# Ternary feed-forward stage: weight loads issued in the stage before, roundings moved between engines, one operand read from PSUM

## The chip, the core and the metric

The kernel runs on one core of a Trainium2 chip. Its engines are TensorE (PE in the profile), VectorE (DVE), ScalarE (ACT), GpSimd (POOL) and SyncE (SP), which issues the DMAs here. The metric is the device time of one launch in microseconds, the median of several runs.

## What is computed

A two-layer block on x of 16 sequences by 128 steps by 256 features: attention, a recurrence over time, a ternary feed-forward, a state-space layer, a long convolution and a mixture of experts, each with a layer norm before it and a residual around it. The change is in the ternary feed-forward:

```python
def act_quant(x):
    scale = 127.0 / jnp.clip(jnp.max(jnp.abs(x), axis=-1, keepdims=True), 1e-05)
    return jnp.clip(jnp.round(x * scale), -128.0, 127.0) / scale
def weight_quant(w):
    scale = 1.0 / jnp.clip(jnp.mean(jnp.abs(w)), 1e-05)
    return jnp.clip(jnp.round(w * scale), -1.0, 1.0) / scale
def bitlinear158(x, w, b):
    return jnp.einsum('bsd,od->bso', act_quant(rms_norm(x)), weight_quant(w)) + b
h = jax.nn.gelu(jax.nn.silu(bitlinear158(x, w1, b1)), approximate=False)
return bitlinear158(layer_norm(h, ln_g, ln_b), w2, b2)
```

Here w1 is 1024 by 256, w2 256 by 1024. The mean of a weight's absolute values must be known before it can be rounded to -1, 0 or 1.

## The kernel before

Every stage is a function that lays out its tiles in SBUF and PSUM and writes one program per engine in a block; the engines meet at a barrier at the end of a block. Within a block each engine works in the order in which its program is written, and waits on semaphores. x lies in SBUF throughout as X, 16 tiles of 128 steps by 256; a group is four tiles.

`stage_wkv` is the recurrence. Its SyncE program issues two small loads (L611, L612), for which ScalarE waits before its first exponential. `stage_ternary_ffn` has two blocks.

The preparing block (from L894): SyncE loads w1, w2 and four rows (L901 to L904). ScalarE sums the absolute values of both weights (L911, L914), then makes the distances of each group from its means (L918), then copies w1 turned out of PSUM (L922). TensorE turns the recurrence's result back in groups (L930), with the matmul that adds up the sums (L937) after the second group, and turns the rounded w1 (L943). VectorE per group adds to X (L954) and takes means and variances (L958 to L963), which is `update`; `farthest` is the largest distance of a group (L969). Between them it makes the scale (L975, L976) and rounds w1 in three passes (L978 to L980). Rounding is the addition of ROUND, 1.5 times 2 to the 23rd, and its subtraction.

The second block: GpSimd rounds w2 in three passes and adds the bias b2 to X. VectorE rounds x, TensorE multiplies by w1, ScalarE applies Silu, and copies w2 turned (L1191); then Gelu (L1185) for all 16 tiles with VectorE's statistics behind it (L1055). Normalising: ScalarE centres a tile (L1200), GpSimd multiplies by the gain (L1115), VectorE adds the shift B (L1067) and takes the largest absolute value (L1069), ScalarE sums the squares (L1206), three tiles behind. Last loop: `quantise2` on VectorE widens a tile (times its factor, plus ROUND, L1085) and rounds it to bf16 (L1088); TensorE turns it (L1141), ScalarE keeps the turned tile (L1222), TensorE multiplies by w2 (L1149), VectorE adds to X (L1092). Tiles take two buffers in turn, even and odd. These loops are written with `tiles`, which makes a loop of the hardware over pairs of tiles.

## Time and profile before

| | us |
|---|---|
| median of 3 runs | 1787.42 (1785.15 to 1790.16) |
| the profiled execution | 1790.3 |
| its span, first to last instruction | 1788.5 |
| TensorE busy in it | 1407.7 (79%) |
| VectorE busy | 1065.7 (60%) |
| ScalarE busy | 727.7 (41%) |
| GpSimd busy | 715.4 (40%) |

The difference between execution and span, 1.8 us, lies around the instructions. Busy shares are means over stages of very different kinds: TensorE is nearly full in attention and experts, and idle for long stretches of the feed-forward stage. What an operation costs must be read in its own stretch.

### The profile page before, as it was taken

The numbers are of one execution on the slowest core, as the hardware profiler recorded it, in microseconds if no ns is written. First come the engines' busy times: TensorE is split into PE (matmuls) and PEld (weight loads), VectorE is DVE, ScalarE is ACT, GpSimd is POOL, SyncE is SP. The second block draws the span as 40 slices with busy tenths as digits, with TensorE's granted clock in tenths as the row PEclk, the third lists the DMA queues.
The fourth block names the chain that finished last, engine by engine and source line by source line (L and its number), as shares of the span: only waits on it lengthen the run. The fifth ranks groups of instructions, "written<-read, shape, count | busy, mean of one in ns | idle before, by whom it ended". The sixth has DMA issues, their size and how long they took to land. (4 is left out here: it accounts for less than half of the span.)

```text
span 1788.5 us, 21475 instructions
## 1 busy us (share of the span) xinstructions
PE 1407.7 (79%) x6823; PEld 1059.8 (59%) x6824; DVE 1065.7 (60%) x1531; ACT 727.7 (41%) x1605; POOL 715.4 (40%) x623
## 2 busy tenths in 40 slices
PE   4999999999994553304768888859169999999997
PEld 3889888888984231103422333249147888888886
DVE  5444444444444778889479999778964333333333
ACT  3344444444444553764465454325034332323321
POOL 2332333233211323282066665478833444434332
PEclk8999999999996875757789999889569999999999
DMA  6212011010000020000000000010020101010001
GB/s 197 63 48 48 1 48 47 17 30 0 0 0 0 0 86 0 0 0 0 14 0 1 0 1 0 1 48 1 29 68 1 48 1 48 1 48 0 0 0 47
DMA packets 38216, 42.17 MB, mean 24 GB/s; under 512 B 4880, under 2 KB 34496, under 8 KB 38016
## 3 DMA queue, kind: packets, MB, share of 16 engines
q1 hardware_dynamic: 38144, 41.30, 8.0%
q8 instruction: 34, 0.56, 0.1%
q14 instruction: 38, 0.31, 0.1%
HBM read 39.19 MB, written 2.10 MB: 23 GB/s over the span
## 5 line engine op out<-in xcount | busy, mean ns | idle before, releaser
L2009 POOL TENSOR_TENSOR moe_hidden_rest<-moe_hidden,moe_hidden_head 128x512 fp32r<-128x512 f32 x100 | 129.5, 1295 | 279.4 <-ACT moe_hidden_head L1950 279.4
L360 POOL TENSOR_TENSOR attn_probs<-attn_probs,attn_inverse_sums 128x512 f32<-128x512 f32 x64 | 66.6, 1041 | 352.7 <-DVE attn_inverse_sums L514 352.7
L2123 DVE TENSOR_TENSOR moe_scaled<-moe_silu,moe_value_bank 128x512 f32<-128x512 f32 x88 | 60.5, 687 | 238.0 <-PE moe_value_bank L1849 235.3
L1508 POOL TENSOR_TENSOR s_u<-s_dx,s_b_rows 128x1024 f32<-128x1024 f32 x64 | 151.4, 2368 | 88.9 <-ACT s_b_rows L1479 84.8
L1974 ACT ACTIVATE moe_silu<-moe_gate_bank 128x512 f32<-128x512 f32 x100 | 59.8, 598 | 303.0 <-PE moe_gate_bank L1849 303.0
L1536 DVE TENSOR_TENSOR_SCAN s_h<-s_decay,s_u 128x1024 f32<-128x1024 f32 x64 | 146.1, 2283 | 8.1 <-ACT s_decay L1488 8.0
L1437 PE MATMUL s_y_bank<-s_hc,all_ident 128*128 128x512 f32 x256 | 135.9, 656 | 2.5 <-ACT s_y L1469 1.4
L558 ACT ACTIVATE attn_probs<-attn_s_bank,attn_neg_max 128x128 f32<-128x128 f32 x256 | 90.5, 366 | 66.9 <-DVE attn_neg_max L507 66.9
L531 ACT ACTIVATE attn_probs_turned<-attn_t_bank 128x512 f32<-128x512 f32 x64 | 38.2, 597 | 164.7 <-PE attn_t_bank L398 164.7
L500 DVE TENSOR_SCALAR attn_keys<-attn_k_bank,attn_bk 128x512 f32<-128x512 f32 x64 | 48.0, 751 | 73.7 <-PE attn_k_bank L379 73.7
L1488 ACT ACTIVATE s_decay<-s_delta,s_a 128x508 f32<-128x508 f32 x128 | 82.4, 680 | 6.6 <-DVE s_h L1536 6.6
L1141 PE MATMUL ffn_turn_bank<-all_identb,ffn_q 128*128 128x128 bf16 x128 | 11.3, 237 | 93.6 <-DVE ffn_q L1088 93.5
L507 DVE TENSOR_REDUCE attn_neg_max<-attn_s_bank 128x4 f32<-128x512 f32 x64 | 44.2, 691 | 65.9 <-PE attn_s_bank L444 64.2
L421 PE MATMUL attn_v_bank<-attn_weight_head,attn_xh 128*128 128x256 f32 x256 | 78.3, 306 | 5.0 <-PEq L69 5.0
L1543 DVE TENSOR_TENSOR s_hc<-s_h,s_c_bank 128x1024 f32<-128x1024 f32 x64 | 78.1, 1221 | 6.3 <-DVE s_h L1536 3.5
L1847 PE MATMUL moe_gate_bank<-moe_xh,moe_weight_head 128*128 128x512 f32 x200 | 79.5, 397 | 1.6 <-issue 1.6
L1847 PE MATMUL moe_y_bank<-moe_hidden_head,moe_weight_head 128*128 128x512 f32 x200 | 79.1, 395 | 1.3 <-POOL moe_hidden_rest L2009 0.8
L1848 PE MATMUL moe_gate_bank<-moe_xh,moe_weight_rest 128*128 128x512 f32 x200 | 79.4, 397 | 0.0
L1479 ACT ACTIVATE s_b_rows<-s_b_bank 128x512 f32<-128x512 f32 x64 | 38.2, 596 | 101.0 <-PE s_b_bank L1421 101.0
L1849 PE MATMUL moe_y_bank<-moe_hidden_rest,moe_weight_head 128*128 128x512 f32 x200 | 78.8, 394 | 0.0
L1848 PE MATMUL moe_y_bank<-moe_hidden_head,moe_weight_rest 128*128 128x512 f32 x200 | 78.8, 394 | 0.0
L1437 PEld LDWEIGHTS s_y_bank<-s_hc,all_ident 128*128 128x128 f32 x256 | 45.8, 199 | 55.2 <-issue 50.9
(333 smaller groups left out, 4199.4 us busy)
## 6 DMA issues: line engine op xcount, KB each, us to landing
moe_raw<-in_moe_gate SPq DMA_DIRECT2D x5, 640.0 KB, 4.1
moe_raw<-in_moe_value SPq DMA_DIRECT2D x5, 640.0 KB, 5.3
moe_raw<-in_moe_down SPq DMA_DIRECT2D x5, 640.0 KB, 7.4
all_x<-in_x SPq DMA_DIRECT2D x4, 512.0 KB, 5.6
all_y<-in_ctx SPq DMA_DIRECT2D x1, 2048.0 KB, 12.5
attn_codes<-in_L_attn_wq_codes SPq DMA_DIRECT2D x8, 256.0 KB, 2.6
attn_scales<-in_L_attn_wq_scales SPq DMA_DIRECT2D x32, 64.0 KB, 3.2
attn_codes<-in_L_attn_wk_codes SPq DMA_DIRECT2D x8, 256.0 KB, 3.8
```

What stands on the lines that cost most here:

```text
L360: nc.gpsimd.tensor_tensor(PR[:, j, :, :], PR[:, j, :, :], RS[:, j, :].unsqueeze(2).to_broadcast([P, GB, T]), ALU.mult).then_inc(probs_made, 1)
L421: nc.tensor.matmul(v_bank[:, k * PW:(k + 1) * PW], XH[:, c, b, :], WH[:, w, 4 + c, :], start=c == 0, stop=False)
L558: last = nc.scalar.activation(PR[:, j, b, :], s_bank[:, b * T:(b + 1) * T], ACT.Exp, bias=NM[:, j, b:b + 1], accum_out=SM[:, j, b:b + 1])
L1437: last = nc.tensor.matmul(y_bank[:, c, :], ident[:, :], hc[:, n % 2, c, :], start=n == 0, stop=n == STATES - 1)
L1488: last = nc.scalar.activation(decay[k % 2][:, c, :].rearrange("p (b t) -> p b t", b=GB)[:, :, 1:T], delta[:, c, GB * g:GB * g + GB, 1:T], ...
L1508: nc.gpsimd.tensor_tensor(u[:, n % RING, :, :].rearrange("p c (b t) -> p c b t", b=GB), dx[:, :, GB * g:GB * g + GB, :], b_rows[:, k % (2 ...
L1536: nc.vector.tensor_tensor_scan(h[:, n % 2, :, :].rearrange("p c t -> p (c t)"), decay[k % 2][:, :, :].rearrange("p c t -> p (c t)"), u[:, ...
L1543: nc.vector.tensor_tensor(hc[:, n % 2, :, :], h[:, n % 2, :, :], c_bank[:, :].unsqueeze(1).to_broadcast([P, CH, GT]), ALU.mult).then_inc(w ...
L1847: nc.tensor.matmul(out, a_head, b_head, start=first, stop=False)
L1848: nc.tensor.matmul(out, a_rest, b_head, start=False, stop=False)
L1849: return nc.tensor.matmul(out, a_head, b_rest, start=False, stop=last)
L2009: nc.gpsimd.tensor_tensor(HL[:, r, :], hidden[:, r, :], HH[:, r, :].bitcast(F32), ALU.subtract).then_inc(hl_made, 1)
```

## The change

The loads of w1, w2 and the four rows are issued by SyncE in `stage_wkv`'s block, behind its own two; the tiles they fill are laid out before that stage. TensorE's matmul for the sums stands after the first group. w1 is rounded by ScalarE in two passes: times the scale plus ROUND, then Sign of that minus ROUND. VectorE makes the scale after the first group, and takes the reductions later. The shift is copied to a PSUM tensor (z_bank[0], unused by then) and the addition reads it there. In the last loop ScalarE widens the odd tiles, and VectorE's and ScalarE's loops are written out.

```diff
@@ stage_wkv, SyncE
                 sp.dma_start(first[:, :], time_first).then_inc(in_, 16)
+                ahead(sp)
@@ stage_ternary_ffn
+        def ahead_sync(sp):
+            sp.dma_start(W1[:, :, :], w1.rearrange("(o p) d -> p o d", p=P)).then_inc(in1, 16)
+            sp.dma_start(W2[:, :, :], w2.rearrange("(o p) h -> p o h", p=P)).then_inc(in2, 16)
+            for to, row in ((B1, b1), (B2, b2), (G, ln_g), (B, ln_b)):
+                sp.dma_start(to[:, :], row.partition_broadcast(P)).then_inc(in_rows, 16)
+            sp.wait_ge(in_rows, 64)
+
+        before(ahead_sync)
...
-            @block.sync
-            def _(sp):
-                sp.dma_start(W1[:, :, :], w1.rearrange("(o p) d -> p o d", p=P)).then_inc(in1, 16)
...
+                act.wait_ge(scaled, 1)
+                act.wait_ge(ends, 2)
+                nc.scalar.activation(W1[:, :, :], W1[:, :, :], ACT.Identity, bias=up[:, :],
+                                     scale=scale[:, 0:1]).then_inc(w1_wide, 1)
+                act.wait_ge(w1_wide, 1)
+                nc.scalar.activation(Q1[:, :, :], W1[:, :, :], ACT.Sign, bias=down_[:, :]).then_inc(ternary, 1)
...
                 turn_back(0)
-                turn_back(1)
                 pe.wait_ge(sized, 2)
                 nc.tensor.matmul(sum_bank[:, :], ones[:, :], size[:, :], start=True, stop=True).then_inc(turned, 1)
+                turn_back(1)
...
                 update(0)
-                update(1)
-                farthest(0)
                 dve.wait_ge(turned, 1)
                 step(nc.vector.tensor_scalar(unit[:, :], sum_bank[:, :], 1.0 / COUNT, 1e-5, ALU.mult, ALU.max))
                 nc.vector.reciprocal(scale[:, :], unit[:, :]).then_inc(scaled, 1)
-                dve.wait_ge(scaled, 1)
-                step(nc.vector.tensor_scalar(W1[:, :, :], W1[:, :, :], scale[:, 0:1], ROUND, ALU.mult, ALU.add))
-                step(nc.vector.tensor_scalar(W1[:, :, :], W1[:, :, :], ROUND, 1.0, ALU.subtract, ALU.min))
-                nc.vector.tensor_scalar(Q1[:, :, :], W1[:, :, :], -1.0, None, ALU.max).then_inc(ternary, 1)
+                update(1)
                 update(2)
-                farthest(1)
+                farthest(0)
                 update(3)
-                farthest(2)
-                farthest(3)
+                for g in range(1, NG):
+                    farthest(g)
...
-                    nc.vector.tensor_tensor(HB[:, n, :], HB[:, n, :], B[:, :], ALU.add).then_inc(h_normed, 1)
+                    nc.vector.tensor_tensor(HB[:, n, :], HB[:, n, :], z_bank[0][:, :], ALU.add).then_inc(h_normed, 1)
...
+                    if r == 0:
+                        nc.vector.tensor_scalar(wide[:, 0, :], HB[:, n, :], fac2[:, n:n + 1], ROUND,
+                                                ALU.mult, ALU.add).then_inc(widened, 1)
+                        dve.wait_ge(widened, n // 2 + 1)
+                    else:
+                        dve.wait_ge(widened_odd, n // 2 + 1)
+                    nc.vector.tensor_scalar(q2[:, r, :], wide[:, r, :], ROUND, None, ALU.subtract).then_inc(rounded2, 1)
...
                 act.wait_ge(silu_done, NB)
+                nc.scalar.activation(z_bank[0][:, :], B[:, :], ACT.Copy).then_inc(shift_kept, 1)
                 tiles(act, gelu)
...
-                tiles(act, keep2)
+
+                def widen(n):
+                    wait(act, rounded2, n - 1)
+                    nc.scalar.activation(wide[:, 1, :], HB[:, n, :], ACT.Identity, bias=up[:, :],
+                                         scale=fac2[:, n:n + 1]).then_inc(widened_odd, 1)
+
+                act.wait_ge(measured, 2 + NB)
+                widen(1)
+                for n in range(NB):
+                    keep2(n, n % 2)
+                    if n % 2 and n + 2 < NB:
+                        widen(n + 2)
```

VectorE's order in the preparing block, from the means of the second group on, before (ffn_low are the negated means, ffn_w the weight w1, ffn_size the largest distances):

```order
L969 TENSOR_REDUCE ffn_size<-ffn_hidden 128x4
L975 TENSOR_SCALAR ffn_unit<-ffn_sum_bank 128x2
L976 RECIPROCAL ffn_scale<-ffn_unit 128x2
L978 TENSOR_SCALAR ffn_w<-ffn_w,ffn_scale 128x2048
L979 TENSOR_SCALAR ffn_w<-ffn_w 128x2048
L980 TENSOR_SCALAR ffn_w_ternary<-ffn_w 128x2048
L954 TENSOR_TENSOR all_x<-all_x,ffn_back 128x1024
```

and now, from the end of the first group on:

```order
L974 TENSOR_SCALAR ffn_low<-ffn_mv 128x4
L986 TENSOR_SCALAR ffn_unit<-ffn_sum_bank 128x2
L987 RECIPROCAL ffn_scale<-ffn_unit 128x2
L965 TENSOR_TENSOR all_x<-all_x,ffn_back 128x1024
L969 BN_STATS ffn_st<-all_x 128x6 x4
L972 BN_AGGR ffn_mv<-ffn_st 128x2 x4
L974 TENSOR_SCALAR ffn_low<-ffn_mv 128x4
```

The scale moved ahead of the second group, and the three passes over w1 are gone from VectorE. They stand on ScalarE's queue, ahead of the distances (ffn_hidden made from all_x):

```order
L916 ACTIVATE ffn_hidden,ffn_size<-ffn_w 128x2048
L919 ACTIVATE ffn_hidden,ffn_size<-ffn_w 128x2048
L922 ACTIVATE ffn_w<-ffn_w,ffn_round_up,ffn_scale 128x2048
L925 ACTIVATE ffn_w_ternary<-ffn_w,ffn_round_down 128x2048
L929 ACTIVATE ffn_hidden<-all_x,ffn_low 128x256 x16
L933 ACTIVATE ffn_w_turned<-ffn_w_bank 128x1024 x2
```

Every distance of ScalarE now waits behind the rounding of w1. In the last loop ScalarE's queue begins so (ffn_q_turned are the kept tiles, ffn_wide the widened ones):

```order
L1233 ACTIVATE ffn_root<-ffn_ssq,all_eps 128x16
L1243 ACTIVATE ffn_wide<-ffn_hidden,ffn_round_up,ffn_fac 128x1024
L1238 ACTIVATE ffn_q_turned<-ffn_turn_bank 128x1024 x2
L1243 ACTIVATE ffn_wide<-ffn_hidden,ffn_round_up,ffn_fac 128x1024
L1238 ACTIVATE ffn_q_turned<-ffn_turn_bank 128x1024 x2
```

where before it held the copies alone. A widening stands between the copy of an odd tile and that of the next even one.

## Rows read from the trace of the kernel before

**Rows 1.** Stretches: us, busy PE, PEld, DVE, ACT, POOL, granted clock, DMA
```profile
655.40:684.80 29.40, 9.45 (x50) 8.57 (x50) 21.06 (x49) 12.43 (x22) 0.00 (x0) 0.56 0.37 130
...
763.90:822.80 58.90, 0.00 (x0) 0.00 (x0) 52.63 (x40) 36.92 (x49) 50.79 (x16) 0.50 0.00 0
822.80:857.40 34.60, 26.04 (x256) 19.99 (x256) 29.60 (x48) 16.37 (x16) 0.00 (x0) 0.91 0.00 0
```

**Rows 2.** Order of time, preparing block: start, us, engine, line, operation [idle before]
```profile
655.44 3.45 PE L930 MATMUL ffn_back<-all_ident,all_y 128*128 128x128 f32 x16 [2.82 <-PEq L69]
...
657.41 1.22 DVE L954 TENSOR_TENSOR all_x<-all_x,ffn_back 128x1024 f32<-128x1024 f32 x1 [3.05 <-PE ffn_back L930]
...
660.60 1.21 DVE L954 TENSOR_TENSOR all_x<-all_x,ffn_back 128x1024 f32<-128x1024 f32 x1
...
662.20 1.91 ACT L911 ACTIVATE ffn_hidden<-ffn_w 128x2048 f32<-128x2048 f32 x1 [10.01 <-DMA ffn_w<-in_L_ffn_w]
...
666.55 0.19 ACT L914 ACTIVATION_READ_ACCUMULATOR ffn_hidden<-ffn_w 128x1 f32 x1
666.64 3.29 ACT L918 ACTIVATE ffn_hidden<-all_x,ffn_low 128x256 f32<-128x256 f32 x8
...
666.78 0.59 PE L937 MATMUL ffn_sum_bank<-ffn_size,all_ones 128*128 128x2 f32 x2 [7.89 <-ACT ffn_hidden L914]
...
669.89 1.29 DVE L978 TENSOR_SCALAR ffn_w<-ffn_w,ffn_scale 128x2048 f32<-128x2048 f32 x1
...
682.83 1.91 ACT L922 ACTIVATE ffn_w_turned<-ffn_w_bank 128x1024 bf16<-128x1024 bf16 x2
682.96 1.22 DVE L969 TENSOR_REDUCE ffn_size<-ffn_hidden 128x4 f32<-128x1024 f32 x1 [0.65 <-ACT ffn_hidden L918]
```

**Rows 3.** Order of time, the statistics behind Gelu
```profile
742.67 19.09 DVE L1055 BATCH_NORM_STATS2 ffn_hst<-ffn_hidden 128x6 f32<-128x512 f32 x32 [5.32 <-ACT ffn_hidden L1185]
```

**Rows 4.** Normalising: two lines' durations (ns min/median/max), then order of time
```profile
L1115 POOL TENSOR_TENSOR ffn_hidden<-ffn_hidden,ffn_gain x16: 2344/3334/3348, 765.3 to 812.7; 128x1024 f32<-128x1024 f32 x16
...
L1067 DVE TENSOR_TENSOR ffn_hidden<-ffn_hidden,ffn_shift x16: 1214/2024/3349, 767.7 to 818.4; 128x1024 f32 x14, 128x1024 f32<-128x1024 f32 x2
...
772.09 1.23 ACT L1200 ACTIVATE ffn_hidden<-ffn_hidden,ffn_shift_by_mean,ffn_hrstd 128x1024 f32<-128x1024 f32 x1
...
774.33 1.22 DVE L1069 TENSOR_REDUCE ffn_size<-ffn_hidden 128x1 f32<-128x1024 f32 x1
774.39 1.06 ACT L1206 ACTIVATE ffn_square<-ffn_hidden 128x1024 f32<-128x1024 f32 x1 [1.07 <-DVE ffn_hidden L1067]
```

**Rows 5.** State-space stage: two lines' durations, ns min/median/max, first and last start
```profile
L1508 POOL TENSOR_TENSOR s_u<-s_dx,s_b_rows x64: 2337/2355/2662, 912.9 to 1148.0; 128x1024 f32<-128x1024 f32 x64
...
L1543 DVE TENSOR_TENSOR s_hc<-s_h,s_c_bank x64: 1220/1220/1222, 919.3 to 1154.9; 128x1024 f32<-128x1024 f32 x64
```

**Rows 6.** Order of time, last loop: its first transposes, and one pair of tiles
```profile
824.42 1.01 PE L1141 MATMUL ffn_turn_bank<-all_identb,ffn_q 128*128 128x128 bf16 x8 [87.50 <-DVE ffn_q L1088]
...
838.43 0.62 PE L1141 MATMUL ffn_turn_bank<-all_identb,ffn_q 128*128 128x128 bf16 x8 [0.21 <-DVE ffn_q L1088]
...
838.89 1.04 PE L1149 MATMUL ffn_y_bank<-ffn_w_turned,ffn_q_turned 128*128 128x256 bf16 x8
839.00 0.75 DVE L1085 TENSOR_SCALAR ffn_wide<-ffn_hidden,ffn_fac 128x1024 f32 x1
839.09 1.02 ACT L1222 ACTIVATE ffn_q_turned<-ffn_turn_bank 128x1024 bf16<-128x1024 bf16 x1 [0.69 <-PE ffn_turn_bank L1141]
839.79 0.69 DVE L1088 TENSOR_SCALAR ffn_q<-ffn_wide 128x1024 bf16<-128x1024 f32 x1
...
842.89 0.75 DVE L1085 TENSOR_SCALAR ffn_wide<-ffn_hidden,ffn_fac 128x1024 f32 x1
```

**Rows 7.** Order of time, start of the recurrence
```profile
563.66 0.20 ACT L665 ACTIVATE wkv_rate<-wkv_rate 128x2 f32<-128x2 f32 x1 [2.31 <-DMA wkv_first<-in_L_xattn_time_first]
...
564.41 0.13 DVE L820 COPY wkv_step_w<-wkv_rate 128x2 f32<-128x2 f32 x1
```

More of the change, by code:

```diff
@@ L566, in _, with stage_wkv @@
                 head_of_heads(LAST - 1, 1)
-def stage_wkv(nc, time_decay, time_first, X, CT, YT, ident, eps):
+def stage_wkv(nc, time_decay, time_first, X, CT, YT, ident, eps, ahead):
     CHUNKS = NG * CH
@@ L847, in _, with stage_ternary_ffn @@
                         divide(k - 1)
-def stage_ternary_ffn(nc, w1, b1, ln_g, ln_b, w2, b2, X, YT, ident, identb, eps, ones):
+def stage_ternary_ffn(nc, w1, b1, ln_g, ln_b, w2, b2, X, YT, ident, identb, eps, ones, before):
     H = 1024
@@ L875, in stage_ternary_ffn @@
         qT = s.sb("q_turned", [P, 2, CH, T], BF16)
-        wide, square = s.sb("wide", [P, H]), s.sb("square", [P, H])
+        wide, square = s.sb("wide", [P, 2, H]), s.sb("square", [P, H])
         shift = s.sb("shift_by_mean", [P, NB])
@@ L891, in stage_ternary_ffn @@
             "y_turned", "y_added", "w2_ternary", "w2_turned", "w2_kept", "scaled", "shift_made", "centred", "gained"))
+        ends, w1_wide, shift_kept, widened_odd = (s.sem(n) for n in ("ends", "w1_wide", "shift_kept", "widened_odd"))
         with ExitStack() as banks, nc.Block() as block:
@@ L1018, in _ @@
                 step = Chain(dve, step_done)
-                step.n = 1 + 2
+                step.n = 1
                 var = mv[:, :, 1]
@@ L1084, in quantise2 @@
                     wait(dve, rounded2, n)
-                    nc.vector.tensor_scalar(wide[:, :], HB[:, n, :], fac2[:, bass.ds(n, 1)], ROUND,
-                                            ALU.mult, ALU.add).then_inc(widened, 1)
-                    dve.wait_ge(widened, n + 1)
-                    nc.vector.tensor_scalar(q2[:, r, :], wide[:, :], ROUND, None, ALU.subtract).then_inc(rounded2, 1)
+                    if r == 0:
[5 more added lines that the diff above has]
+                    nc.vector.tensor_scalar(q2[:, r, :], wide[:, r, :], ROUND, None, ALU.subtract).then_inc(rounded2, 1)
                 def add(n, r):
                     dve.wait_ge(y_made, n + 1)
-                    nc.vector.scalar_tensor_tensor(X[:, n, :], y_bank[r][:, :], dq2[:, bass.ds(n, 1)], X[:, n, :],
+                    nc.vector.scalar_tensor_tensor(X[:, n, :], y_bank[r][:, :], dq2[:, n:n + 1], X[:, n, :],
                                                    ALU.mult, ALU.add).then_inc(y_kept, 1)
-                tiles(dve, leading(quantise2, add))
-                add(NB - 2, 0)
-                add(NB - 1, 1)
+                for n in range(NB + 2):
+                    if n < NB:
+                        quantise2(n, n % 2)
+                    if n >= 2:
+                        add(n - 2, n % 2)
             @block.gpsimd
@@ L2167, in build @@
                                 before=begin)
-            stage_wkv(nc, a["L0_xattn_time_decay"], a["L0_xattn_time_first"], X, CT, YT, ident, eps)
             stage_ternary_ffn(nc, *(a[f"L0_ffn_{n}"] for n in ("w1", "b1", "ln_g", "ln_b", "w2", "b2")),
-                              X, YT, ident, identb, eps, ones)
+                              X, YT, ident, identb, eps, ones,
+                              before=lambda ahead: stage_wkv(nc, a["L0_xattn_time_decay"], a["L0_xattn_time_first"],
+                                                             X, CT, YT, ident, eps, ahead))
             with ExitStack() as part:
```

18 lines of the change are left out of this document (10 added, 8 removed).

## Prediction

> **What bounds the kernel now.** One core runs the stages one after another with barriers between them, so what a stage gains the kernel gains, if nothing later depends on when it starts. I read the table by stages first [rows 1]: the feed-forward stage takes 655.4 to 857.4 us, 202 of 1788.5, and in the stretches that the change touches no engine is busy all the time. In the preparing block (655.4 to 684.8) VectorE is busy 21.06 of 29.40 us. In the normalising stretch (763.9 to 822.8) VectorE is busy 52.63 and GpSimd 50.79 of 58.90: both are nearly full, with one elementwise operation of GpSimd and two of VectorE per tile. In the last loop (822.8 to 857.4) VectorE leads with 29.60 of 34.60. I then read the order of time in each for what is waited for.
>
> Preparing block [rows 2]: ScalarE sat 10.01 us until the first weight had landed, and took its absolute sums from 662.20 to 666.74; TensorE's two matmuls for the sum began at 666.78, so the scale came only after that. VectorE then spent three passes on w1 from 669.89 (the first 1.29 long), and the block ended with its last reduction (682.96 + 1.22) and ScalarE's two copies (682.83 + 1.91 = 684.74).
>
> Normalising [rows 4]: GpSimd's multiplication takes 2344 ns at its shortest and 3334 in the median; VectorE's addition of the shift 1214 and 2024. The shortest of each are those with nothing beside them: the first tile of GpSimd (from 765.3) and the last addition (at 818.4). The two stretch each other: 2.34 us of GpSimd plus 1.0 us is the 3.3 us rhythm of this stretch. Where GpSimd runs the same 128x1024 operation beside VectorE operations that read one input from PSUM, the state-space stage, nothing is stretched: 2355 ns median for GpSimd, 1220 for VectorE, 64 times each [rows 5].
>
> Last loop [rows 6]: a pair of tiles takes 842.89 - 839.00 = 3.89 us. VectorE does two widenings (0.75), two roundings (0.69) and two additions to X in it and doesn't wait in between.
>
> **Part 1, the preparing block.** Removed: the wait for the weights, and three VectorE passes (3.7 us together). Added: two ScalarE passes over w1. ScalarE starts when TensorE does, about 655.45, and the two sums take 1.91 + 0.19 each with their accumulator reads: 659.5, and 0.59 for the matmuls, 660.1 [rows 2]. VectorE's chain of one group takes 660.60 - 657.41 = 3.19 us, so group 0 is done at 660.6, the scale (two operations of 0.2) at 661.1. The sum now stands ahead of the second group's transposes: they begin at about 659.95 and take half of the 3.45 us that 16 took, so VectorE gets group 1 at 661.75, 0.65 late. From there VectorE runs without a gap: three groups (9.57) and four reductions (1.14 each as they follow one another, the last 1.22), 675.97. ScalarE's rounding of w1 has no row; 128x2048 without pointers is 1.91, and twice the 1.23 of a 128x1024 pass with two pointers would be 2.46; the pointers add 0.17 there, 1.23 against the squares' 1.06 [rows 4], and I take 1.91 + 0.17 = 2.1. Two such passes end at 665.4. Group 0's distances (half of the 3.29 that eight took, 1.7) are made at 667.1, and VectorE asks for them at 668.2: 1.1 us of cover, and if it is gone the block ends later by what is over. ScalarE's last distances come 1.7 after group 3's means (672.5), then two copies of 1.91 together: 676.1. So the block ends at 676.1 instead of 684.74: **-8.6**. It can't fall under -9.4 (group 1 not late) nor over -6.5 (each pass 1 us longer than I take it).
>
> The loads move to the front of the recurrence. Six transfers queue behind the two small ones there; the second of those landed at 563.66 by ScalarE's wait, and VectorE took the exponential's result at 564.41 [rows 7]. ScalarE was done at 563.87, 0.54 us ahead. Being issued first they should land first: 0. If they shared the engines with the large ones and landed 8 us after issue as those did, it would be up to +4.4. SyncE's wait for all rows then has the 90 us of the recurrence as cover.
>
> **Part 2, one copy added.** The shift is copied to PSUM between ScalarE's weight copies and the first Gelu. ScalarE is on the path there: VectorE waits 5.32 us for the first Gelu and then sets the pace itself for 19.09 us [rows 3]. A 128x1024 copy from PSUM is 1.02 [rows 6] and one to it should be the same, so **+1.0** (0.9 to 1.1).
>
> **Part 3, the addition from PSUM.** GpSimd then takes 2.34 per tile, VectorE 1.21 + 1.22 and some 0.07 us between them, 2.5 with the loop's jump; ScalarE 1.06 + 0.19 + 1.23 less what overlaps, 2.3. VectorE becomes the bound. Before: from the first addition (767.7) to the end of the last reduction (818.4 + 1.21 + 1.22 and the gap, 821.0), 53.3 us [rows 4]. After: 15 x 2.5 + 2.5 = 40.0. **-13.3**; at most -14.3 (2.44 per tile), at least -11.7 (2.6). The ring over three tiles, square, centre, gain, addition, is 1.06 + 1.23 + 2.34 + 1.21 and four handovers, 6.1, so 2.0 per tile, and doesn't bind.
>
> The Trainium skill (SBUF — State Buffer, Who interferes with whom) says that a VectorE operation with two SBUF inputs and a GpSimd one that reads SBUF exclude each other entirely, and that one SBUF input leaves GpSimd alone. By full exclusion a tile would take 2.34 + 1.21 = 3.55; the trace has 3.3, so some fixed part overlaps. The sum would not change by it, since what is left after the change is VectorE's own 2.5.
>
> **Part 4, the last loop.** Even tiles keep VectorE's widening; odd ones get ScalarE's, which takes 1.23 where VectorE's took 0.75. VectorE's pair falls to 3.89 - 0.79 = 3.1, less what the loop's jumps took; TensorE's is 2 x (0.46 + 1.04) = 3.0, ScalarE's 2 x 0.93 + 1.14 = 3.0 (operations that follow at once overlap by 0.09). But one ring is longer: ScalarE's queue has the keeping copy of odd tile n, then the widening of n + 2; then come VectorE's rounding, TensorE's turning and the copy of n + 2. That is 0.93 + 1.23 + 0.69 + 0.62 and three handovers of 0.06 = **3.65** per pair [rows 6], against 3.89. The first pair saves one widening (0.7), the other six 0.24 each: **-2.1**. Ends: 0 if each handover costs 0.14, and -6.0 (0.7 + 6 x 0.89) if the 3.0 of the engines were reached.
>
> The Trainium skill (ScalarE: Activation LUTs, Rules for kernel authors) gives additions and multiplications to VectorE, not ScalarE. The rows agree on one operation, 0.75 against 1.23. By that rule part 4 would be 0 or a loss and the sum 2.1 smaller; the ring decides, and it is rival B.
>
> **Sum.** -8.6 + 1.0 - 13.3 - 2.1 = -23.0. The profiled execution took 1790.3 with 1788.5 of span; it would take 1767.3. The median of the runs is 1787.4, so I forecast **1764.4**. Runs of one kernel differ here by 0.3% (1785.15 to 1790.16), so under 5.4 us nothing can be told from no change.
>
> **Rivals.**
> A: the pair's rhythm is the engines', not the ring's: -6.0 in part 4, 1760.5. For it: TensorE and ScalarE have 3.0 of work only. Against: the order in ScalarE's queue is fixed.
> B: the ring costs more than before. TensorE starts this loop at its lower clock (0.50 granted in the stretch before, 1.2 GHz), where eight transposes took 1.01 and not 0.62 [rows 6]; if that lasted, the ring is 4.05, and part 4 is +0.3: 1766.8.
> C: the two small loads wait for the large: +4.4, 1768.8.
> D: GpSimd is held back although the addition reads PSUM: part 3 is 0, and the kernel takes 1777.7. Against it stand 64 undisturbed pairs [rows 5]; for it only that there the operations don't always begin together.
> E, the other side: reading the shift from PSUM is slow in this loop, since 16 additions in a row read the same two banks. The point from which it decides is an addition of 1.21 + (13.3 + 9.7)/16 = 2.65 us; at 3.0 the kernel takes 16 x 0.35 = 5.6 us more than before, 1793. The 1220 ns of the 64 multiplications that read a PSUM operand speak against it.
> F: the load is not what ScalarE waited for, and it starts late all the same (a barrier that I misread): part 1 keeps only the three passes, -3.7, and the kernel takes 1769.3.
>
> **Chances.** Forecast 0.66, A 0.08, B 0.10, C 0.04, D 0.04, E 0.02, F 0.06. The range has the ends of the terms that I hold for likely (-6.0 and +0.3 in part 4, 2 us either way for the median of three runs) and reaches to C and F: 1759 to 1769.5. Faster by over 0.3%: all but E and the worst of D, 0.97; within 0.3%: 0.01; slower: 0.02.
>
> **What would show it.** In the profile after: ScalarE's first pass starting within 0.2 us of TensorE's first transposes; a block of 20.7 us instead of 29.4; GpSimd's multiplication at 2.34 us median and the addition at 1.21 to 1.28; VectorE without idle between tiles there; 3.65 us between the odd roundings of the last loop. Wrong it would be if GpSimd's median stayed over 3 us, if VectorE waited for ScalarE's distances in the first block, if table loads were added, or if later stages moved.

## The result and the profile after

| | before | after |
|---|---|---|
| median of 4 runs | 1788.70 (1785.15 to 1790.16) | 1771.50 (1769.80 to 1771.85) |
| ratio | | 0.9901, 95% interval 0.9884 to 0.9919 |
| the profiled execution | 1790.3 | 1769.8 |
| its span | 1788.5 | 1768.0 |

The change makes the kernel 17.2 us faster by the medians, 20.5 by the two profiled spans. Forecast were 1764.4 and a range of 1759 to 1769.5: the direction was right, the gain was 6 to 7 us too large, and the median lies 2.0 us above the range. One remark on the numbers below: some executions of most kernels, the one before too, take about 15 us more, which in the two of them that were profiled lies in an unchanged stage (last section); where a median holds several of them, that of the other executions, called undisturbed, is given beside it.

I cut the traces at the same events (starts of the recurrence, the preparing block, the second block, the first quantising and so on). The gain and what is missing separate at once:

| stretch, us | before | after |
|---|---|---|
| start to recurrence (attention) | 560.1 | 563.5 |
| recurrence | 95.3 | 95.7 |
| preparing block | 29.6 | 21.0 |
| second block to first quantising | 16.0 | 16.1 |
| quantising and Silu | 36.4 | 34.8 |
| to the first Gelu | 4.2 | 5.1 |
| Gelu and its statistics | 22.4 | 22.4 |
| normalising | 56.9 | 43.3 |
| last loop, to its last addition | 35.9 | 34.1 |
| all later stages | 931.7 | 932.0 |

The table by stretches of the changed kernel (us, busy PE, PEld, DVE, ACT, POOL, granted clock, DMA):

```profile
659.20:680.20 21.00, 8.93 (x50) 7.98 (x50) 17.32 (x48) 16.39 (x25) 0.00 (x0) 0.58 0.01 1
680.20:696.30 16.10, 0.40 (x2) 0.13 (x2) 13.71 (x14) 1.99 (x4) 14.47 (x3) 0.50 0.00 1
696.30:731.20 34.90, 23.95 (x110) 8.59 (x110) 28.77 (x45) 21.73 (x33) 5.84 (x1) 0.90 0.00 0
758.60:801.90 43.30, 0.00 (x0) 0.00 (x0) 37.55 (x32) 36.60 (x49) 37.16 (x16) 0.50 0.00 0
801.90:836.40 34.50, 25.48 (x256) 19.59 (x256) 24.60 (x47) 25.39 (x25) 0.00 (x0) 0.89 0.00 1
```

The first, fourth and fifth lines answer to [rows 1]. In the preparing block ScalarE is now as busy as VectorE (16.39 against 17.32 of 21.0). In normalising DVE fell from 52.63 to 37.55 and POOL from 50.79 to 37.16, though the additions, reductions and multiplications are the same in number (the window before also reached over eight small operations of VectorE behind them, under 2 us): they no longer stretch each other.

Order of time in the preparing block, against [rows 2]:

```profile
659.23 1.91 ACT L916 ACTIVATE ffn_hidden<-ffn_w 128x2048 f32<-128x2048 f32 x1 [3.22 <-PEq L69]
659.25 1.94 PE L941 MATMUL ffn_back<-all_ident,all_y 128*128 128x128 f32 x8 [2.82 <-PEq L69]
...
663.18 0.59 PE L947 MATMUL ffn_sum_bank<-ffn_size,all_ones 128*128 128x2 f32 x2 [1.99 <-ACT ffn_hidden L919]
...
663.62 5.36 PE L941 MATMUL ffn_back<-all_ident,all_y 128*128 128x128 f32 x24
...
664.80 2.10 ACT L922 ACTIVATE ffn_w<-ffn_w,ffn_round_up,ffn_scale 128x2048 f32<-128x2048 f32 x1 [1.68 <-DVE ffn_scale L987]
665.61 1.22 DVE L965 TENSOR_TENSOR all_x<-all_x,ffn_back 128x1024 f32<-128x1024 f32 x1 [0.84 <-PE ffn_back L941]
...
666.93 2.00 ACT L925 ACTIVATE ffn_w_ternary<-ffn_w,ffn_round_down 128x2048 bf16<-128x2048 f32 x1
...
668.84 4.97 ACT L929 ACTIVATE ffn_hidden<-all_x,ffn_low 128x256 f32<-128x256 f32 x12
...
676.28 3.46 DVE L980 TENSOR_REDUCE ffn_size<-ffn_hidden 128x4 f32<-128x1024 f32 x3
676.41 1.70 ACT L929 ACTIVATE ffn_hidden<-all_x,ffn_low 128x256 f32<-128x256 f32 x4 [2.60 <-DVE ffn_low L974]
678.02 1.91 ACT L933 ACTIVATE ffn_w_turned<-ffn_w_bank 128x1024 bf16<-128x1024 bf16 x2
```

ScalarE's first sum starts 0.02 us ahead of TensorE's first transposes, the sum of the sums stands after eight of them (663.18), and the second group's addition starts 6.4 us into the block, where the forecast had 6.35. The two passes over w1 take 2.10 and 2.00 (forecast 2.1 each), and the chain that ends the block is VectorE's means of group 3, ScalarE's distances (676.41, 2.60 idle before) and its two copies.

Durations in normalising, ns min/median/max, GpSimd's multiplication and then VectorE's addition, against [rows 4]:

```profile
L1130 POOL TENSOR_TENSOR ffn_hidden<-ffn_hidden,ffn_gain x16: 2347/2355/2369, 759.9 to 794.7; 128x1024 f32<-128x1024 f32 x16
```

```profile
L1075 DVE TENSOR_TENSOR ffn_hidden<-ffn_hidden,ffn_z_bank x16: 1209/1209/1222, 762.4 to 799.4; 128x1024 f32 x14, 128x1024 f32<-128x1024 f32 x2
```

3334 ns became 2355 and 2024 became 1209. The state-space stage had shown 2355 and 1220 [rows 5]: GpSimd's to the nanosecond, VectorE's within 1%.

One pair of tiles in the last loop, against [rows 6]:

```profile
822.08 0.74 DVE L1096 TENSOR_SCALAR ffn_wide<-ffn_hidden,ffn_fac 128x1024 f32<-128x1024 f32 x1
...
823.46 1.23 ACT L1243 ACTIVATE ffn_wide<-ffn_hidden,ffn_round_up,ffn_fac 128x1024 f32<-128x1024 f32 x1
...
824.60 1.01 ACT L1238 ACTIVATE ffn_q_turned<-ffn_turn_bank 128x1024 bf16<-128x1024 bf16 x1
824.83 0.69 DVE L1101 TENSOR_SCALAR ffn_q<-ffn_wide 128x1024 bf16<-128x1024 f32 x1 [0.89 <-ACT ffn_wide L1243]
...
825.83 0.74 DVE L1096 TENSOR_SCALAR ffn_wide<-ffn_hidden,ffn_fac 128x1024 f32<-128x1024 f32 x1
```

This pair takes 825.83 - 822.08 = 3.75 us; the last five pairs take 3.69 in the mean (3.59 to 3.75). VectorE now waits 0.89 for ScalarE's widened tile, and that started when the copy ahead of it in ScalarE's queue was done (823.46): the forecast's ring, 0.10 longer than forecast.

What is missing is in attention, which the change doesn't touch: the recurrence starts 3.4 us later. SyncE's issues there, in order of time, in the changed kernel and one line of the kernel before:

```profile
12.00 1.88 SPq L291 DMA_DIRECT2D attn_scales<-in_L_attn_wk_scales  x4
...
14.39 4.56 SPq L291 DMA_DIRECT2D attn_scales<-in_L_attn_wv_scales  x4
```

```profile
14.80 1.88 SPq L291 DMA_DIRECT2D attn_scales<-in_L_attn_wv_scales  x4
```

The same four issues take 4.56 us instead of 1.88 and end 2.3 us later (18.95 against 16.68). A second set of weights and scales follows, and GpSimd's first multiplication that waits for it starts 3.5 us later, before and after:

```profile
50.69 0.72 POOL L305 TENSOR_TENSOR attn_codes<-attn_codes,attn_scales 128x256 f32<-128x256 f32 x1 [15.58 <-DMA attn_scales<-in_L_attn_wo_scales]
```

```profile
54.20 0.73 POOL L305 TENSOR_TENSOR attn_codes<-attn_codes,attn_scales 128x256 f32<-128x256 f32 x1 [17.67 <-DMA attn_scales<-in_L_attn_wo_scales]
```

Behind it in GpSimd's queue stands the first operation on the probabilities, and TensorE, which turns them, waits 6.68 us for that instead of 4.14. From there to the start of the recurrence the two kernels run alike. The experiments had to say whether the late start was chance or belongs to the change.

### The profile page after: what moved, and what is told of

Its sections match the earlier page's. It is cut to its first block and busy times, and to the rows that moved or that the text cites. A ratio compares the mean times of both kernels' runs of the same rounds, so it can differ in the third digit from the quotient of the medians.

```text
span 1768.0 us, 21395 instructions
## 1 busy us (share of the span) xinstructions
PE 1403.2 (79%) x6824; PEld 1057.5 (60%) x6824; DVE 1040.9 (59%) x1522; ACT 741.9 (42%) x1616; POOL 702.1 (40%) x623
## 5 line engine op out<-in xcount | busy, mean ns | idle before, releaser
L1876 PE MATMUL moe_gate_bank<-moe_xl,moe_weight_head 128*128 128x512 f32 x200 | 78.3, 392 | 0.0
```

The lines of the kernel that those rows point to most:

```text
L1876: return nc.tensor.matmul(out, a_head, b_rest, start=False, stop=last)
```

## Experiments

All ran beside the kernel before. "Start" is the start of the recurrence, "issue" the duration of that third group of scale loads; both come from the one execution of each run that was profiled.

**e1, the changed kernel again.**

> The changed kernel once more. The stage itself became 24.7 us shorter in the first profile (655.41 to 857.30 before, 659.22 to 836.45 after), but the recurrence began 3.5 us later (563.54 against 560.06), in code that the change does not touch. Theory 1, chance: the first weight loads of attention land at different times from run to run, so that the start of the recurrence moves by some us in either kernel; then this profile has it anywhere between 559 and 565, and the median gain goes towards 23 us. Theory 2, the changed program delays the start by itself: the recurrence begins at 563 or later again, and the gain stays at 17 to 20 us.

Median 1777.64 of 12, ratio 0.9935 (0.9905 to 0.9965); the six undisturbed runs 1770.3, against 1788.5 of the kernel before. Start 561.6, issue 4.03. The stretches behind the start agree with the first profile to 0.9 us.

**e2, part 1 alone.** From the changed kernel, parts 2 to 4 undone:

```diff
-HB[:, n, :], HB[:, n, :], z_bank[0][:, :], ALU.add)
+HB[:, n, :], HB[:, n, :], B[:, :], ALU.add)
-    nc.scalar.activation(z_bank[0][:, :], B[:, :], ACT.Copy).then_inc(shift_kept, 1)
...
+    tiles(dve, leading(quantise2, add))
```

> The kernel before with the preparing block's part alone: loads in the recurrence, w1 rounded by ScalarE, the scale after the first group. Both theories: the block takes 21.0 us instead of 29.6, 8.6 less, and the last two parts stay as before (57.0 us for normalising, 36.4 for the last loop). Theory 1: the kernel gains 8 to 9 us and the recurrence begins where chance puts it. Theory 2, if the moved loads are the cause: the gain is 3 to 6 us and the recurrence begins at 563 or later. If the prefetch merely moves the wait, the recurrence itself grows (95.4 us before) by more than 1.

Block 21.0 us against 29.6, normalising 57.0, start 560.3, issue 2.33. Undisturbed 1780.9 against 1788.5: -7.6.

**e3, parts 2 and 3 alone.** From the kernel before:

```diff
+    nc.scalar.activation(z_bank[0][:, :], B[:, :], ACT.Copy).then_inc(shift_kept, 1)
     tiles(act, gelu)
-HB[:, n, :], HB[:, n, :], B[:, :], ALU.add)
+HB[:, n, :], HB[:, n, :], z_bank[0][:, :], ALU.add)
```

> The kernel before with the shift read from PSUM alone, and the one copy that it needs. If GpSimd and VectorE hold each other only where VectorE reads two operands from SBUF, GpSimd's multiplication falls from 3334 to 2344 ns in the median, the addition from 2024 to 1210, the stretch by 13.6 us, and the copy costs 1.0: 12.6 us less in all. Rival: the rhythm was set by ScalarE and VectorE anyway; then it falls by less than 5 us. Theory 2 would take 3.5 us from this gain as well only if any change of the program does it.

Median 1776.81, ratio 0.993 (0.9902 to 0.9958). That is -11.7 against the undisturbed 1788.5, where 12.6 was expected. Normalising 43.3, the copy +0.9, start 560.5, issue 2.40.

**e4, part 4 alone.** From the kernel before:

```diff
+    if r == 0:
...
+    else:
+        dve.wait_ge(widened_odd, n // 2 + 1)
...
-    tiles(dve, leading(quantise2, add))
+    for n in range(NB + 2):
...
+    if n % 2 and n + 2 < NB:
+        widen(n + 2)
```

> The kernel before with the last loop's part alone: odd tiles widened by ScalarE, loops written out. The ring theory: 3.65 to 3.75 us per pair against 3.89, the loop 1.8 to 2.1 us shorter; within 0.3% in time. The rival that the engines' work of 3.0 us sets the pace: 5 to 6 us shorter.

Last loop 34.8 against 35.9, and yet undisturbed 1791.4 against 1788.5, ratio 1.0017 (0.9999 to 1.0036). Start 564.0, issue 4.34. So the late start comes with part 4, and by the undisturbed medians part 4 alone costs more than it gains; the full interval just reaches to no change.

**e5, part 4 with hardware loops.** From the changed kernel:

```diff
-    for n in range(NB + 2):
...
+    with dve.Fori(1, NB // 2) as i:
+        for r in range(2):
+            quantise2(2 * i + r, r, i)
+            add(2 * i + r - 2, r)
...
+    with act.Fori(1, NB // 2 - 1) as i:
+        keep2(2 * i, 0)
+        keep2(2 * i + 1, 1)
+        widen(2 * i + 3)
```

> The changed kernel with its last feed-forward loop kept as a hardware loop of pairs on VectorE and ScalarE (ScalarE still widens the odd tiles, one pair ahead); the same instructions on the data run, in the same order. Theory 1 (the programs whose last loop is written out are slower in attention, because of that form): attention's first scale loads are issued in about 2 us each again instead of 4 to 4.6 us, the recurrence starts at about 560.3 us, and the ratio to the kernel before is about 0.988 (1788.5 -> 1767). Theory 2 (the late start has nothing to do with the written-out loop, it comes with the ScalarE widening's tiles and their addresses or by chance): recurrence at 561.5 to 564 as in the changed kernel, ratio 0.990 to 0.992. In both the last loop takes 3.7 us a pair, since the register reads of a loop end lie in the wait.

Start 560.6, issue 1.88. Undisturbed 1767.1 of five, ratio 0.9876 (0.9836 to 0.9916). A pair takes 3.88, not the 3.7 expected.

**e6, only the form.** From the kernel before, the last loop written out on VectorE and ScalarE, nothing else:

```diff
-    tiles(dve, leading(quantise2, add))
+    for n in range(NB + 2):
+        if n < NB:
+            quantise2(n, n % 2)
+        if n >= 2:
+            add(n - 2, n % 2)
-    tiles(act, keep2)
+    for n in range(NB):
+        keep2(n, n % 2)
```

> The kernel before with only the form of its last feed-forward loop changed: written out for all 16 tiles on VectorE and ScalarE, VectorE still widens every tile, no other change. Theory 1 (the form of the program slows attention's first loads): first scale loads 4 us, recurrence starts at 562 to 564 us, kernel 2 to 4 us slower than before (ratio 1.001 to 1.002). Theory 2: no change at all in the first 560 us, the last loop within 1 us of before, ratio 1.000.

Start 563.0, issue 4.41, so the form brings the late start without any of the change's work. But the last loop fell from 35.9 to 34.2, and the total did not move: 1788.9 against 1788.5 undisturbed. Beside e4 this is also the test of sharing with all else equal: both loops are written out, both kernels start late, TensorE's granted clock over the loop is 0.87 in both, and the loop with ScalarE's share takes 34.8 against 34.2.

**e7, the loads back in the preparing block.**

```diff
 # stage_wkv, SyncE
-    ahead(sp)
 # stage_ternary_ffn, first block
+    @block.sync
+    def _(sp):
+        ahead_sync(sp)
```

> The changed kernel with the loads of w1, w2 and the four rows put back into the preparing block on SyncE's queue; all else as changed. The prediction took the move at no cost in the recurrence and a gain inside the preparing block only through the first read of w1. Theory 1: the preparing block goes from 21.0 to 24 to 27 us, because the size of w1, its sum and the rounding now form the chain that ends the block from the time the loads land; kernel 3 to 6 us slower than the changed one; recurrence unchanged to 0.3 us. Theory 2 (the moved loads cost what they save, by slowing the recurrence): block longer but recurrence shorter by as much, total the same.

The block takes 27.4 instead of 21.0, slightly more than the 24 to 27 expected; undisturbed 1776.8 against the changed kernel's 1770.3 in e1. The recurrence is 96.0, in the span of all others (95.3 to 97.1 with the loads inside it or not). The chain in order of time:

```profile
663.24 1.91 ACT L919 ACTIVATE ffn_hidden<-ffn_w 128x2048 f32<-128x2048 f32 x1 [9.00 <-DMA ffn_w<-in_L_ffn_w]
...
667.84 0.59 PE L950 MATMUL ffn_sum_bank<-ffn_size,all_ones 128*128 128x2 f32 x2 [9.30 <-ACT ffn_hidden L922]
```

ScalarE waits 9.00 us for w1, and the sum comes 10.3 us into the block instead of 3.9. The move of the loads is 6.4 of part 1's 8.6 us; what is left with late loads is 2.2.

**e8, the widening ahead of the copy.**

```diff
     for n in range(NB):
-        keep2(n, n % 2)
         if n % 2 and n + 2 < NB:
             widen(n + 2)
+        keep2(n, n % 2)
```

> The changed kernel with ScalarE's widening of the next odd tile placed ahead of the copy of the present odd tile, instead of behind it. Theory 1 (the ring of the prediction: the last loop's pair of 3.75 us is set by waits through VectorE's subtraction, TensorE's turn, ScalarE's copy and then its widening, not by an engine's work): pair 3.0 to 3.3 us, last loop 4 to 5 us shorter, kernel 1766 against 1770. Theory 2 (the copy is then late for TensorE and the ring only moves): pair stays at 3.7 us, no gain.

1768.2, ratio 0.9867 (0.9833 to 0.99). In its order of time VectorE no longer waits for ScalarE but for TensorE's product:

```profile
825.44 0.48 DVE L1105 SCALAR_TENSOR_TENSOR all_x<-ffn_y_bank,ffn_dq,all_x 128x256 f32<-128x256 f32 x1 [0.88 <-PE ffn_y_bank L1164]
...
825.84 0.75 DVE L1096 TENSOR_SCALAR ffn_wide<-ffn_hidden,ffn_fac 128x1024 f32<-128x1024 f32 x1
...
829.38 0.74 DVE L1096 TENSOR_SCALAR ffn_wide<-ffn_hidden,ffn_fac 128x1024 f32<-128x1024 f32 x1
```

The last five pairs take 3.60 in the mean (3.54 to 3.75), against 3.69 in the changed kernel, and the last loop 33.5, the shortest of all runs. Both theories missed: the ring was broken, and another wait stood right behind it, so 3.0 us a pair was not to be had by this order either.

**e9, w2 rounded by ScalarE.** The stretch ahead of the first quantising, 16 us of small operations, was in no part. Order of time in the changed kernel:

```profile
680.27 1.98 POOL L1118 TENSOR_SCALAR ffn_w<-ffn_w,ffn_scale 128x2048 f32<-128x2048 f32 x1 [27.72 <-SPq L995]
...
682.32 7.13 POOL L1121 TENSOR_SCALAR ffn_w<-ffn_w 128x2048 f32<-128x2048 f32 x1
...
683.16 3.73 DVE L1036 TENSOR_TENSOR ffn_rstd<-ffn_rstd,ffn_high 128x16 f32<-128x16 f32 x1
...
687.14 2.35 DVE L1038 TENSOR_SCALAR ffn_dq<-ffn_size 128x16 f32<-128x16 f32 x1
...
689.54 5.37 POOL L1124 TENSOR_SCALAR ffn_w_ternary<-ffn_w 128x2048 bf16<-128x2048 f32 x1
689.81 3.40 DVE L1040 TENSOR_TENSOR ffn_fac<-ffn_fac,ffn_rstd 128x16 f32<-128x16 f32 x1
693.24 1.69 DVE L1041 TENSOR_SCALAR ffn_dq<-ffn_dq,ffn_unit 128x16 f32<-128x16 f32 x1
```

```diff
-    nc.gpsimd.tensor_scalar(W2[:, :, :], W2[:, :, :], scale[:, 1:2], ROUND, ALU.mult,
...
+    nc.scalar.activation(W2[:, :, :], W2[:, :, :], ACT.Identity, bias=up[:, :],
+                         scale=scale[:, 1:2]).then_inc(w2_ternary, 1)
+    act.wait_ge(w2_ternary, 1)
+    nc.scalar.activation(Q2[:, :, :], W2[:, :, :], ACT.Sign, bias=down_[:, :]).then_inc(w2_ternary, 1)
```

> The changed kernel with w2 rounded by two ScalarE activations as w1 is, behind its second square root of the second block, instead of by GpSimd's three passes. In the changed kernel VectorE's small operations (128x16) between that square root and the first quantising take 3.73, 2.35, 3.40 and 1.69 us beside GpSimd's passes, against 0.17 to 0.25 us alone, and ScalarE is idle from 682.9 to 696.2 us. Theory 1 (those passes hold VectorE's ports): the stretch from the start of the second block to the first quantising goes from 16.1 to 5 us; ScalarE's two passes (2.1 + 2.0 us) set the first copy of turned codes at 687 instead of 696.2, so the kernel gains 9 us, 1761 against 1770. Theory 2 (what TensorE's clock then is sets the end: the quantise and Silu loop runs longer by as much): stretch shorter, loop longer, total within 2 us of the changed kernel.

```profile
683.47 2.08 ACT L1179 ACTIVATE ffn_w<-ffn_w,ffn_round_up,ffn_scale 128x2048 f32<-128x2048 f32 x1
683.60 0.25 DVE L1035 RECIPROCAL ffn_high<-ffn_root 128x16 f32<-128x16 f32 x1 [0.37 <-ACT ffn_root L1178]
683.89 0.17 DVE L1036 TENSOR_TENSOR ffn_rstd<-ffn_rstd,ffn_high 128x16 f32<-128x16 f32 x1
...
684.80 0.17 DVE L1040 TENSOR_TENSOR ffn_fac<-ffn_fac,ffn_rstd 128x16 f32<-128x16 f32 x1
...
685.58 2.00 ACT L1182 ACTIVATE ffn_w_ternary<-ffn_w,ffn_round_down 128x2048 bf16<-128x2048 f32 x1
```

The same 128x16 operations take 0.17 us; the stretch went from 16.1 to 5.7 and the kernel to 1761.21 (1759.89 to 1762.48), ratio 0.9849 (0.9835 to 0.9862), 8.8 us under the changed kernel on the same chip (e16). TensorE's clock did not take it back: quantising and Silu took 35.0.

**e10, all that helped.**

> All that helped: the changed kernel with its last loop as a hardware loop on both engines, ScalarE widening the next odd tile ahead of the copy of the present one, and w2 rounded by ScalarE. If the gains add: recurrence starts at 560.5 us (against 561.6 to 563.5 in the changed one), 9 us less ahead of the first quantising, last loop 33.5 us; kernel 1757, ratio 0.982. If the early start is chance, 1759 to 1760.

1756.09 (1754.65 to 1758.85), ratio 0.9823 (0.981 to 0.9837), the fastest of all. Start 558.3, issue 2.47. The last loop took 35.8, not 33.5: in a hardware loop the early widening gives nothing, a pair takes 3.89.

**e11 and e12, one engine written out.** From e5, ScalarE's loop or VectorE's.

> The looped version with ScalarE's part of the last loop alone written out; VectorE's is a hardware loop. Tells which engine's written-out program goes with the late start. Theory 1 (the length of the whole program or ScalarE's part counts): third group of scale loads issued in 4.0 to 4.6 us and recurrence from 561.5 us or later. Theory 2 (VectorE's part counts): issued in 1.9 to 2.4 us and recurrence from 560.1 to 560.6 us.

> The looped version with VectorE's part of the last loop alone written out; ScalarE's is a hardware loop. Theory 1 (length of the whole program): issue of the third group of scale loads 4.0 to 4.6 us, recurrence from 561.5 us or later, in this run and in the one with ScalarE written out. Theory 2 (VectorE's part): late here alone. Should only one of the two be late, that engine's instructions are what counts; should neither, it takes both.

Group of scale loads, and GpSimd's wait for the last scales (us in total, times, longest), in e11:

```profile
14.44 2.44 SPq L291 DMA_DIRECT2D attn_scales<-in_L_attn_wv_scales  x4
```

```profile
POOL attn_codes L305 <- DMA attn_scales<-in_L_attn_wo_scales: 22.0, 1, 22.0
```

and in e12:

```profile
15.21 3.68 SPq L291 DMA_DIRECT2D attn_scales<-in_L_attn_wv_scales  x4
```

```profile
POOL attn_codes L305 <- DMA attn_scales<-in_L_attn_wo_scales: 24.8, 1, 24.8
```

Start 560.6 and 563.0, and 1768.9 (1765.90 to 1769.71) against 1771.9 (1770.47 to 1772.28) on one chip: 3.0 us without overlap, although e12's feed-forward stage is 1.3 us shorter. GpSimd, which scales attention's weights, gets the last scales of the first set 2.8 us later. That wait alone does not decide: in e15 below it ended at 25.79, later than in the changed kernel (25.34), and the start was early. What parts all early from all late profiles is the second set: GpSimd's first multiplication for it starts at 49.7 to 51.9 us in the early ones and at 53.3 to 56.4 in the late ones.

**e13 to e16, length or form.** The built programs of VectorE had 1287 to 1291 instructions in every early kernel and 1308 or more in every late one (waits on semaphores and jumps not counted; with them 1905 to 1908, and 1929 or more). e13 is e5 with 24 fills of one column behind the last loop; e14 is e5 with two other VectorE loops written out.

```diff
@@ e13
+    for k in range(24):
+        nc.vector.memset(padding[:, k:k + 1], 0.0)
@@ e14
-    tiles(dve, gather)
+    for n in range(NB):
+        gather(n, n % 2)
-    tiles(dve, normalise)
+    for n in range(NB):
+        normalise(n, n % 2)
```

> The looped version (VectorE's program 1287 instructions, ScalarE's 1138) with 24 fills of one column each (128x1) added to VectorE's program behind its last feed-forward loop, ahead of the last two additions: 1311 instructions, no loop written out. Theory 1 (the length of VectorE's program): third group of scale loads 3.5 to 4.6 us to issue, recurrence from 561.5 us or later, though the added instructions run 250 us after it starts. Theory 2 (the written-out form of the last loop): 1.9 to 2.5 us and 558.3 to 560.6 us. The fills themselves may cost 1 to 3 us at the loop's end in both.

> The looped version with VectorE's loops that gather the statistics and that normalise written out for all 16 tiles; the last loop stays a hardware loop. VectorE's program: 1317 instructions. Theory 1 (length): late start as in the padded one. Theory 2 (the last loop's form): early start; nothing else changes, since those loops wait for ScalarE and GpSimd. If both these runs start late, any 20 instructions on VectorE do it.

> The looped version once more, beside the changed kernel on one chip. If the late start is what the written-out form costs: 1766 to 1769 us, 2 to 3.5 us less than the changed kernel. If its gain was between chips: within 1 us of it.

> The changed kernel once more, as the partner of the looped one: 1770 to 1772 us, ratio 0.990, third group of scale loads 3.5 to 4.6 us to issue, recurrence from 561.5 us or later.

| | VectorE instructions | issue | start | undisturbed median |
|---|---|---|---|---|
| e13 padded | 1311 | 4.38 | 562.5 | 1771.2 |
| e14 others written out | 1317 | 4.15 | 561.9 | 1771.1 |
| e15 looped again | 1287 | 1.88 | 559.1 | 1765.1 (3 of 6) |
| e16 changed kernel again | 1308 | 4.40 | 563.0 | 1770.0 |

Both start late though their last loop is a hardware loop, and e13's fills are executed some 820 us after the issue that they delay. It is the length of VectorE's program that goes with it, not the form of the last loop. All instructions that were added stand in the feed-forward stage, behind attention; whether their place matters was not tried. The undisturbed total of e15 agrees (-4.9), but it is of three executions, and its full interval (0.9836 to 0.9949) can't be told from the changed kernel's.

**e17 and e18, without ScalarE's widening.** e10 with VectorE widening every tile, once looped, once written out.

> The best version so far (1756.1 us: hardware loops, w2 rounded by ScalarE, ScalarE widens odd tiles ahead of the copy) without ScalarE's widening: VectorE widens all tiles, as in the kernel before. VectorE's program 1290 instructions. Theory 1 (ScalarE's widening brings nothing): last loop 35.7 to 36.1 us against 35.8, early start (third group of scale loads 1.9 to 2.5 us to issue), kernel 1755 to 1758. Theory 2 (it is worth what the prediction said): last loop 2 us longer, kernel 1758 to 1759.

> The same with the last loop written out on VectorE and ScalarE, VectorE's program 1316 instructions. Theory 1: pair 3.57 us, last loop 34.2 us, 1.6 less than with hardware loops, but the late start back (3.5 to 4.6 us to issue, recurrence from 561.5 us), so kernel 1756 to 1759, no better than the looped one. Theory 2 (the start has nothing to do with the length): start early, kernel 1754.

e17: last loop 36.6, longer than the 35.7 to 36.1 of its first theory, start 558.3, issue 2.06, 1757.55 (1756.11 to 1761.32), ratio 0.9829 (0.9798 to 0.986). e18: last loop 34.6, start 565.8, issue 3.77, undisturbed 1758.7 of four, ratio 0.9866 (0.9817 to 0.9915). Widenings two tiles apart, e18:

```profile
815.73 0.74 DVE L1094 TENSOR_SCALAR ffn_wide<-ffn_hidden,ffn_fac 128x1024 f32<-128x1024 f32 x1
...
819.30 0.74 DVE L1094 TENSOR_SCALAR ffn_wide<-ffn_hidden,ffn_fac 128x1024 f32<-128x1024 f32 x1
```

and, with ScalarE's share and hardware loops, e15:

```profile
816.09 0.75 DVE L1096 TENSOR_SCALAR ffn_wide<-ffn_hidden,ffn_fac 128x1024 f32 x1
...
819.97 0.75 DVE L1096 TENSOR_SCALAR ffn_wide<-ffn_hidden,ffn_fac 128x1024 f32 x1
```

3.57 and 3.88 us a pair. VectorE alone, written out, has as short a pair as e8's order (3.60), and e18 has the latest start of all.

## Why the prediction was right and where it failed

**Part 1, -8.6: right.** 29.6 to 21.0, in the first profile, in e1 and in e2 alone. Three quarters are the moved loads (6.4, e7); the other changes of the block are worth 2.2 when the loads are late, not rival F's 3.7. The cover of 1.1 us for group 0's distances held. The loads' move at 0 held too, against rival C: the recurrence takes 95.4 to 97.1 in the profiles with them and 95.3 to 96.9 in those without. F fell with ScalarE's start at 659.23.

**Part 2, +1.0: right.** +0.9, a copy of 1.03 us.

**Part 3, -13.3: right.** 56.9 to 43.3 is -13.6, and e3 shows it alone. D and E fell with the two rows of durations. On the rule of the Trainium skill (SBUF — State Buffer, Who interferes with whom): that one SBUF input leaves GpSimd alone agrees, 2355 ns for each of 16; that two exclude each other entirely does not for these operations as a whole, 3.33 against the 3.55 of full exclusion.

**Part 4, -2.1: -1.8, -1.4 and -1.8 in the three profiles of the changed kernel, -1.1 alone (e4), but for another reason.** The ring exists (3.75 where VectorE waits for ScalarE, for 3.65), and rival A, the engines' rhythm, was refuted twice, by 3.75 and by e8. But the gain over 3.89 is not ScalarE's. VectorE alone in written-out form takes 3.57 (e6, e18), so sharing in the order of the changed kernel makes a written-out pair 0.1 longer in the mean and 0.18 at its end, and the written-out loop 0.6 longer (e4 against e6). Looped, the pair is the same (3.88), and the loop some 0.6 shorter at the same granted clock (e15, 35.3, against 35.9, both 0.89), which is the first pair's saving. Only with e8's order is the shared loop not longer than VectorE's alone (33.5 against 34.2 and 34.6). The prediction took 3.89 as VectorE's work and did not ask how much of it was the loop: 0.3 us, and it is VectorE's loop, since ScalarE's alone written out leaves 3.89 (e11). The Trainium skill (ScalarE: Activation LUTs, Rules for kernel authors) gives this arithmetic to VectorE; the runs say more for that than rival B did: in the written-out form it is right here, except in e8's order.

**The step that failed** is the prediction's first sentence: "what a stage gains the kernel gains, if nothing later depends on when it starts". It put the time ahead of the stage at no change, without a reason, and had no term for it. Its last part named the danger ("or if later stages moved"), and looked only behind the stage. By the table the stage gains 24.6, with 1.6 of it in quantising and Silu, where this profile of the kernel before was high: the others have 33.9 to 35.9. Then come +3.4 at the start, +0.4 in the recurrence and +0.3 behind: -20.5. The written-out loop makes VectorE's program longer, and with that SyncE's issue of attention's third scale group takes longer, 4.2 us in the median instead of 2.2. In 20 profiles there is no exception: eight with 1291 instructions or fewer have an issue of 1.88 to 2.47 us and start the recurrence at 558.3 to 560.6; twelve with 1308 or more have 3.48 to 4.56 and 561.5 to 565.8. As a cost of the form it is 2.8 us between the groups' medians. With it as a term the sum would be -23.0 + 2.8 = -20.2, so 1767.2 from 1787.4.

That explains 2.8 of the 7.1 us between forecast and median. Another 1.3 is the base: the prediction took 1787.4, the median of three; with the fourth run it is 1788.7, and undisturbed runs elsewhere had 1787.0 to 1788.6. The last 3 us are not located. The profiled pair has a gain of 20.5 because its execution before, 1790.3, lies above all four of the median and the one after is the fastest of its four; between undisturbed medians the gain is 18.2 (e1) and 17.0 (e16), 2 to 3 us less than the sum with the new term. Profiles of one program differ by nearly as much ahead of the stage: the changed kernel starts the recurrence at 561.6 to 563.5.

**Open** is why the length matters. The Trainium skill (Runtime: NRT & Kernel Launch, Instruction fetch mechanics) says that instructions are fetched in blocks of 256, by each engine's own DMA queue. No run here shows such a fetch at this place: the table of DMA queues has 38 packets of the one instruction queue (39 in e18) and 34 or 35 of the other, and in no profile does one of them start between 1 and 26 us, where the slow issue lies. By that rule steps would lie 256 instructions apart, counted from a start that no view here shows; measured is one step, between 1291 and 1308.

## What to carry to other kernels

A stage can't be priced alone when its edit changes the length of a program: compare the start of every unchanged stage too, and test the form (loop or written out) apart from the work. An operand moved to PSUM frees two engines that stretch each other at the price of one copy, and here the nearest pair of undisturbed rows priced it within 1%. Before sharing work between engines, ask what part of the loop's rhythm is work: here 0.3 of 3.89 us was the loop itself.

## What the hardware showed that I had not expected

Small operations of VectorE can be held behind GpSimd: four of 128x16 took 3.73, 2.35, 3.40 and 1.69 us beside GpSimd's passes over w2, and 0.17 to 0.23 in e9. Whether GpSimd's passes paid too is not shown: the second and third took 7.13 and 5.37 us where the first took 1.98, but they took 7.09 and 5.36 in the kernel before, where VectorE's held operations lay elsewhere in them (4.52, 1.51, 3.40 and 1.69 us), so it can be their own cost. Taking the passes off GpSimd shortened the stretch by 10.4 us, more than part 1.

Attention's loads depend on the length of another engine's program, as told above.

The convolution, unchanged in all kernels, has two rhythms, and in the two profiled executions that were long (e7, 1792.0 against 1776.8 undisturbed, and e15, 1780.6 against 1765.1) they are the 15 us. The stage takes 134.9 and 136.5 us there, 119.9 to 122.0 in the other eighteen. One of VectorE's eight rounds there in the changed kernel, and one in e7, in order of time:

```profile
1220.90 4.42 DVE L1702 TENSOR_REDUCE all_y<-conv_weighed 128x512 f32<-128x4096 f32 x1 [0.25 <-POOL conv_weighed L1678]
1225.23 4.54 DVE L1678 TENSOR_TENSOR conv_weighed<-conv_kv,conv_xt 128x448 f32<-128x448 f32 x5
1230.02 4.42 DVE L1702 TENSOR_REDUCE all_y<-conv_weighed 128x512 f32<-128x4096 f32 x1 [0.25 <-POOL conv_weighed L1678]
```

```profile
1247.88 4.42 DVE L1705 TENSOR_REDUCE all_y<-conv_weighed 128x512 f32<-128x4096 f32 x1
1252.22 6.37 DVE L1681 TENSOR_TENSOR conv_weighed<-conv_kv,conv_xt 128x448 f32<-128x448 f32 x5
1258.63 4.42 DVE L1705 TENSOR_REDUCE all_y<-conv_weighed 128x512 f32<-128x4096 f32 x1
```

Five products beside GpSimd's take 4.54 us or 6.37, so a round takes 9.1 or 10.7. In e7 and e15 five rounds go so, and the first takes 17.4 instead of 9.1, which is the larger half of the difference. In the short rhythm VectorE waits 0.25 us or more for GpSimd's last product each round; in the long one it waits in one round of eight, and GpSimd waits for it in five. The later stages took 948.4 us in e7 and 945.3 in e15's profile, against 930.3 to 932.9 in the other profiles. Which rhythm an execution falls into is not decided by the program: e5 and e15 are the same one, and e5's profile has the short rhythm. That the long executions without a profile are of this kind is likely and not shown.
